# A vision tower on one core: the edge convolution runs two images ahead, its sum and statistics move to mid-step

**Trace summary.** One profiled execution on the slowest core, in us unless ns is written; L12 is line 12 of the kernel. 1 busy time (PEld: TensorE's weight loads), 2 busy tenths in 40 slices (PEclk: granted clock), 3 DMA queues, 4 the chain that ended last, 5 costly groups with the idle time before them and its releaser, 6 DMA issues.

```text
span 703.7 us, 13474 instructions
## 1 busy us (share of the span) xinstructions
PE 608.3 (86%) x3883; PEld 469.0 (67%) x3883; DVE 478.6 (68%) x1167; ACT 376.7 (54%) x1015; POOL 338.8 (48%) x316
## 2 busy tenths in 40 slices
PE   1478988989899898998997979889799999999892
PEld 0355665746657566575665968778579999987772
DVE  4446768679686896869874647575885555448885
ACT  3144545546455374554757567672555666544553
POOL 3471442715436263312364655747752333337773
PEclk9788999989999899899999999999999999999996
DMA  3310807135080440714001203415234555423443
GB/s 114 89 46 25 269 1 251 44 124 170 1 289 2 161 130 1 246 45 149 0 1 29 86 0 114 139 62 182 105 106 143 178 171 180 146 73 113 128 130 110
DMA packets 58925, 76.61 MB, mean 109 GB/s; under 512 B 7016, under 2 KB 50936, under 8 KB 58616
## 3 DMA queue, kind: packets, MB, share of 16 engines
q1 hardware_dynamic: 51192, 54.98, 25.0%
q0 software_dynamic: 7680, 20.98, 8.7%
HBM read 31.75 MB, written 44.04 MB: 108 GB/s over the span
## 4 chain that ended last, share of the span: by engine, by line
PE 42%; DVE 27%; ACT 11%; issue 10%; POOL 5%; DMA 3%; DVEq 0%; SPq 0%; ACTq 0%; POOLq 0%
PE bank L591 18%; PE bank L601 5%; POOL picked L577 5%; PE bank L635 4%; PE bank L699 4%; ACT prob L1051 3%; DVE root L1306 3%; PE bank L715 3%; DVE negmax L1393 2%; DVE root L1309 2%; PE bank L904 2%; PE bank L656 2%; DVE root L1311 2%; DVE pT L1399 2%; DMA picked<-xs,index 2%
## 5 line engine op out<-in xcount | busy, mean ns | idle before, releaser
L1051 ACT ACTIVATE prob<-bank,negmax 128x128 f32<-128x128 f32 (+1 forms) x256 | 105.0, 426 | 65.1 <-DVE negmax L1393 64.9
L699 PE MATMUL bank<-idf,prob 128*128 128x128 f32 x384 | 64.8, 293 | 14.7 <-ACT prob L1051 14.7
L1399 DVE COPY pT<-bank 128x512 f32<-128x512 f32 x96 | 65.5, 682 | 12.5 <-PE bank L699 12.5
L1393 DVE TENSOR_REDUCE negmax<-bank 128x2 f32<-128x512 f32 (+1 forms) x96 | 64.7, 680 | 3.8 <-PE bank L690 3.1
L570 POOL DMA_DIRECT2D xs<-tile_y x64 | 34.7, 541 | 67.2 <-issue 67.2
L553 POOL DMA_INDIRECT xs<-XR,index x48 | 48.4, 1009 | 30.1 <-DVE index L1587 16.4
L699 PEld LDWEIGHTS bank<-idf,prob 128*128 128x128 f32 x384 | 42.0, 144 | 28.6 <-ACT prob L1051 19.3
L450 POOL TENSOR_TENSOR qkr<-rcos,rsin 128x512 f32<-128x512 f32 x16 | 20.3, 1270 | 84.5 <-DVE rsin L1359 84.5
L690 PEld LDWEIGHTS bank<-QKT 64*128 64x128 f32 x256 | 35.4, 185 | 32.6 <-issue 32.6
L577 POOL DMA_INDIRECT picked<-xs,index x48 | 48.3, 1007 | 16.8 <-issue 15.0
L1051 ACT ACTIVATION_READ_ACCUMULATOR prob<-bank,negmax 128x1 f32 x256 | 54.0, 211 | 0.0
(11 more groups left out here) (206 smaller groups left out, 1657.6 us busy)
## 6 DMA issues: line engine op xcount, KB each, us to landing
xs<-pattern SPq DMA_DIRECT2D x6, 4224.0 KB, 14.7
xt<-xs SPq DMA_DIRECT2D x64, 128.0 KB, 2.2
xs<-tile_y POOLq DMA_DIRECT2D x64, 128.0 KB, 2.2
staged<-in_expertsT SPq DMA_DIRECT2D x17, 384.0 KB, 3.9
xin<-in_x SPq DMA_DIRECT2D x24, 256.0 KB, 7.1
result<-Hb SPq DMA_DIRECT2D x16, 128.0 KB, 2.0
xs<-pattern SPq DMA_DIRECT2D x1, 1280.0 KB, 11.2
w<-in_w1T SPq DMA_DIRECT2D x1, 1024.0 KB, 4.9
```

The costliest lines, as they stand in the source:

```text
L699: mm = pe.transpose(TP[n % 2][:, q * P:q * P + P], prob[:, n % 2, q * P:q * P + P], idf[:])
L1051: a = act.activation(prob[:, n % 2, h * keys:h * keys + keys], S[k][:, h * keys:h * keys + keys], ACT.Exp, bias=negmax[:, u, n, h:h + 1], ...
L1393: dve.tensor_reduce(negmax[:, u, n, 0:heads], S[k][:].rearrange("p (h k) -> p h k", h=heads), AX.X, ALU.max, negate=True).then_inc(sem["ne ...
L1399: dve.tensor_copy(pT[:, n // 3 % 2, 4 * (n % 3):4 * (n % 3) + 4], TP[n % 2][:].rearrange("p (q k) -> p q k", q=4)).then_inc(sem["pT_copied ...
```

**Starting point.**

| what | value |
|---|---|
| time, median of 3 runs | 706.83 us (705.84 to 711.61) |
| profiled execution, own time / span of its profile | 706.0 us / 703.7 us |
| busy over the span: TensorE / VectorE / ScalarE / GpSimd | 86% / 68% / 54% / 48% |
| chain that ended last: TensorE / VectorE / ScalarE | 42% / 27% / 11% |
| one step of the loop (135.15 to 178.90 us) | 43.75 us |
| TensorE busy in that step, granted clock | 39.52 us, 0.92 |

**Reference program.**

```python
# x: (8, 3, 256, 256); T = 256 tokens (image rows) of D = 256 per image, 16 heads
gray  = einsum('bchw,c->bhw', x, w)
edges = conv(gray, scharr, 'SAME')                 # two 3x3 filters
h     = abs(edges).sum(axis=1) / 2
x1    = layernorm(h)                               # the block's input
hn    = layernorm(x1) * norm1_w + norm1_b
Q, K, V = hn @ wq.T, hn @ wk.T, hn @ wv.T          # per head; Q and K get rotary terms
attn  = softmax(Q K^T / 4 + window mask) V
x2    = x1 + attn @ wo.T * ls1
...                                                # second norm, feed-forward, residual
h     = h + block(x1)
h     = h + experts(layernorm(h))                  # shared expert and top 4 of 16
```

**Change tried.** Convolution two images ahead.

In step i TensorE convolves image i+2 instead of i+1, after unit 0 as before. VectorE sums the edges of image i+2 and takes their statistics after unit 7 (`EDGE_AT`), and the first norms of image i+1, whose statistics are from the step before, come right after unit 0. The normalized tokens `x1` are written after unit 6 (`TOKENS_AT`) instead of 9. GpSimd and ScalarE make gray image i+3 in step i. The prologue now also holds the convolution of image 1 (between the V projection and the transpositions of Q and K), its edges, and gray image 2. Step 6 has no convolution any more, and the loops of TensorE and VectorE take one pair of steps less, which is written out.

```diff
             def conv(m, v):
                 pe.wait_ge(sem["gray_ready"], m + 1)
-                w(pe, sem["qkT_act"], 4 * m)
-                w(pe, sem["qkT_dve"], 4 * m)
+                w(pe, sem["rope_terms"], 6 * m if isinstance(m, int) and m == 1 else 0)
+                w(pe, sem["v_ready"], 2 * m if isinstance(m, int) and m == 1 else 0)
+                w(pe, sem["qkT_act"], 4 * (m - 1))
+                w(pe, sem["qkT_dve"], 4 * (m - 1))
...
-            def norm_turn(m):
+            def norm_turn(m, ahead):
+                if ahead:
+                    pe.wait_ge(sem["abs_ready"], 2 * (m + 1) + 1)
...
             # TensorE, turn_qk
+                    if isinstance(m, int) and m == 0:
+                        pe.wait_ge(sem["abs_ready"], 4)
...
             # TensorE, step
-                    if front and n == 0:
-                        conv(i + 1, 1 - u)
+                    if ahead and n == 0:
+                        conv(i + 2, u)
...
             # TensorE, prologue
             project_v(0)
+            conv(1, 1)
             for n in range(8):
                 turn_qk(0, n)
...
             # ScalarE, step
-                    if front and n == 0:
-                        edges(i + 1)
+                    if ahead and n == 0:
+                        edges(i + 2)
                     if gray_next and n == GRAY_AT:
-                        gray_high(i + 2, u)
+                        gray_high(i + 3, 1 - u)
...
             # ScalarE, prologue
+            edges(1)
             for n in range(0, 8, 2):
                 qkT_copy(0, 0, n)
+            gray_high(2, 0)
...
             # VectorE, step
                     if front and n == 0:
-                        edge_sum(i + 1)
-                    if front and n == 1:
                         first_norms(i + 1)
-                    if front and n == 1:
                         normalize_first(i + 1)
...
-                    if front and n == 9:
+                    if front and n == TOKENS_AT:          # 6
                         normalize_tokens(i + 1, 1 - u)
+                    if ahead and n == EDGE_AT:            # 7
+                        edge_sum(i + 2)
...
             # VectorE, prologue
+            edge_sum(1)
...
             # GpSimd, step and prologue
-                    make_gray(i + 2, u)
+                    make_gray(i + 3, 1 - u)
...
-                    gray_low(i + 2, u)
+                    gray_low(i + 3, 1 - u)
...
             for t in range(NT):
                 rope_low(0, t)
+            make_gray(2, 0)
+            gray_low(2, 0)
```

More of the change, by code:

```diff
@@ L70 @@
 NG = 4
+TOKENS_AT, EDGE_AT = 6, 7
 RAW_SLOTS = (3, 4, 5, 6, 8, 9, 10, 11)
@@ L477, in h2_low, with step @@
                                    ).then_inc(sem["h2T_low"], 1)
-            def step(i, u, front, tail, gray_next):
+            def step(i, u, front, tail, ahead, gray_next):
                 if gray_next:
-                    make_gray(i + 2, u)
+                    make_gray(i + 3, 1 - u)
                 if tail:
@@ L508, in _ @@
             pool.wait_ge(sem["ls2_applied"], 1)
-            step(0, 0, True, False, True)
+            step(0, 0, True, False, True, True)
             with pool.Fori(0, (NIMG - 4) // 2) as j:
[L511 to L514, removed]
+                step(2 * j + 1, 1, True, True, True, True)
+                step(2 * j + 2, 0, True, True, True, True)
+            step(NIMG - 3, 1, True, True, True, False)
+            step(NIMG - 2, 0, True, True, False, False)
             pool.wait_ge(sem["w1_high"], 1)
@@ L658, in turn_qk, with project_out @@
                 mm.then_inc(sem["qkT_done"], 1)
-            def project_out(l, front):
+            def project_out(l, ahead):
                 pe.wait_ge(sem["ao_ready"], 2 * (l + 1))
                 pe.wait_ge(sem["wo_scaled"], 1)
-                if front:
-                    pe.wait_ge(sem["abs_ready"], 2 * (l + 3))
+                if ahead:
+                    pe.wait_ge(sem["abs_ready"], 2 * (l + 4))
                 project(Fb[1], aoT, wo).then_inc(sem["wo_done"], 1)
@@ L738, in raw_column, with step @@
                 hidden_column(0, f, Fb[1][:])
-            def step(i, u, front, tail):
+            def step(i, u, front, tail, ahead):
                 for n in range(UNITS):
@@ L744, in step @@
                     if front and n == 4:
-                        norm_turn(i + 1)
+                        norm_turn(i + 1, ahead)
                     turn_probs(i, n)
@@ L750, in step @@
                         raw_column(RAW_SLOTS.index(n))
-                    if front and n == 0:
-                        conv(i + 1, 1 - u)
+                    if ahead and n == 0:
+                        conv(i + 2, u)
                     if tail and n == 2:
-                        project_out(i - 1, front)
+                        project_out(i - 1, ahead)
                     if front and n == 4:
@@ L775, in _ @@
             pe.wait_ge(sem["const_a"], 16 * len(first_constants))
-            norm_turn(0)
+            norm_turn(0, False)
             project_qk(0, 0)
@@ L784, in _ @@
             pe.wait_ge(sem["const_b"], 16 * len(later_constants))
[L785 to L789, removed]
+            step(0, 0, True, False, True)
+            with pe.Fori(0, (NIMG - 4) // 2) as j:
+                step(2 * j + 1, 1, True, True, True)
+                step(2 * j + 2, 0, True, True, True)
+            step(NIMG - 3, 1, True, True, True)
+            step(NIMG - 2, 0, True, True, False)
+            step(NIMG - 1, 1, False, True, False)
             def hidden_layer(b, columns):
@@ L1127, in _ @@
             act.wait_ge(sem["qkT_done"], 8 * NIMG)
-            step(NIMG - 1, 1, False, True, False)
+            step(NIMG - 1, 1, False, True, False, False)
             def hidden_layer(b, columns):
@@ L1487, in _ @@
                               ).then_inc(sem["wo_scaled"], 1)
[L1488 to L1492, removed]
+            edge_sum(1)
+            step(0, 0, True, False, True)
+            with dve.Fori(0, (NIMG - 4) // 2) as j:
+                step(2 * j + 1, 1, True, True, True)
+                step(2 * j + 2, 0, True, True, True)
+            step(NIMG - 3, 1, True, True, True)
+            step(NIMG - 2, 0, True, True, False)
+            step(NIMG - 1, 1, False, True, False)
             residual(NIMG - 1, 1)
```

**Predicted.** It took TensorE to set the pace through the convolution, then VectorE, whose late edge sum and roots leave TensorE dry. Steps 0 to 5 save 18 us, step 6 saves 7, the prologue costs 5: 20 less, 686 us, range 675 to 699.

**Effect.** Run time went up by 2.8%.

The changed kernel takes 724.72 us (median of 4 runs, 723.44 to 726.63) against 706.34 us before (median of 4 runs, 705.82 to 711.61): ratio 1.028, 95% interval 1.0227 to 1.0333. It is slower by 18 us.

What follows compares the result with a forecast made beforehand.

Steps and rivals of the forecast that it cites:

- The roots fit into the 4.69 us: Step's head: VectorE's roots, about 4 us, fill its wait for the edges; TensorE's 11.2 us become 6.7, 4.5 less per step.
- Edge sum and statistics, 2.0 us, move to mid-step: Both move to a stretch where VectorE is busy 19.53 of 21.20 us; 1.5 of their 2.0 us taken as lost.
- Net 3.0 us for each of steps 0 to 5: Loop steps 0 to 5: the head's 4.5 us gain after the 1.5 us loss, 18 us less in all.
- Step 6 about 7 us less: Last step, with neither convolution nor edge sum any more: about 7 us less.
- the prologue 5 us more: Before the loop: a convolution of some 5 us, partly in a TensorE gap, and gray image 2; together 5 us more.
- Nothing for the rows of image 3: Step 0: the sum has no term for loading image 3's rows; it names only gray image 2, in the prologue.
- The way to the other side: Mid-step: GpSimd's rotary operations stop moved tokens and statistics, 4 to 5 us per step, about 724 us; slower by over 1%: 0.05.

**Why the prediction was wrong.**

**The main cause of the 18 us is one wait at the pipeline's start.** With the convolution two images ahead, step 0 (from its convolution to the next) wants gray image 3 where it wanted image 2, but the load queue still asked for its rows only behind image 2's halo (the rows at the seam of its halves) and a prefill, a store of 4224 KB. GpSimd waited 20.56 us for them, ScalarE 16.18 us for GpSimd, TensorE 15.61 us for ScalarE, and step 0 took 59.33 us instead of 40.14. With the rows loaded one image earlier and nothing else changed, step 0 took 41.85 us and the kernel 706.55 instead of 724.72. The kernel before with that load order alone took 706.91.

Between the forecast of 20 us less and the measured 18 us more lie 38 us. Step 0 makes 22 of them (19.19 more where 3.0 less was forecast), steps 1 to 4 make 13 (0.82 more for 12 less), and what follows makes 4 (6.39 less for 10); the prologue was 1 us better than forecast.

The prediction's steps, in order:

- *The roots fit into the 4.69 us in which VectorE stood still for the edges, TensorE goes through without a gap, 4.5 us less per step.* This held: in steps 1 to 4 the Q and K projection ends 4.3 to 5.8 us sooner after the convolution's start, and in step 2 TensorE has no wait between the convolution and that end.
- *Edge sum and statistics, 2.0 us, move to mid-step; 1.5 us of them are lost.* This failed in size. The stretch from the projection to the next convolution grew by 4.5 to 5.8 us in steps 1 to 4, and not by 1.5; in step 2 it went from 21.2 to 27.0 us. The moved work there, with the tokens, held VectorE for some 5 us ahead of its first copy of turned (transposed) Q. TensorE waited 3.56 us for that copy, and its clock was 0.87 over the stretch where it had been 1.00. The sum priced the work by its own length, and not by what stands behind it in VectorE's list.
- *Net 3.0 us for each of steps 0 to 5, 18 us.* Steps 1 to 4 came out 0.82 us longer together, and step 0 19.19 us longer.
- *Step 6 about 7 us less, the prologue 5 us more.* The prologue held, 4.38 more before step 0's convolution. Step 6 held in part: from step 5's convolution to the end it is 6.39 less, 1.37 of it in step 5, so 5.0 for the 7.
- *Nothing for the rows of image 3.* This is the step that failed most. The sum counted gray image 2 in the prologue, but that step 0 now wants image 3, and when its rows arrive, stood in it at nothing and without a reason. It made GpSimd stand 20.56 us in step 0. The trace of the kernel before gave a warning: there these rows, requested at 69.23 behind a prefill, let GpSimd start at 87.16, 34.6 us after step 0's convolution had begun.
- *The way to the other side: GpSimd stops the moved work in mid-step, about 724 us.* The time matches by chance. The stretching was there, tokens 1.69 us instead of 0.73 and edge sum 1.81 instead of 0.69, but the head gave back its full gain, and steps 1 to 4 were 0.82 us slower in all; the wait in step 0 made the 18 us. With tokens and edge sum behind GpSimd's rotary work, and the rows loaded early, they took 0.73 and 0.68 us, steps 1 to 4 took 38.5 to 38.8 us each, and the kernel 681.52 us.

The stretched edge sum agrees with the Trainium skill, "SBUF — State Buffer", section "Who interferes with whom": a VectorE instruction with two SBUF inputs contends with a GpSimd instruction that reads SBUF, and the order of issue decides which of the two is held up. The edge sum has two such inputs: 1.81 us beside GpSimd's rotary subtraction, 0.68 behind it.

Some things stay open. Moving the tokens and the edge sum back changed both their order before VectorE's copies and their overlap with GpSimd; no run parts the two, though of the 5 us the stretch is 2.1 (1.69 - 0.73 and 1.81 - 0.69). How much of the late arrival of image 3 is due to the prefill ahead of it, and how much to the halo that it waited for, was not tried. The moved work set back without the early loads was not run. The early loads also leave a smaller wait in step 0: TensorE stands 2.3 us for image 2's halo, in the changed kernel and with the loads early.

**What to carry to other kernels.**

When a stage of a software pipeline is moved one step ahead, move its loads one step ahead too, and look at the first step by itself: the loop may have slack where the start has none. A wait in an engine's list also holds what stands behind it, as ScalarE's 16.18 us here held TensorE for 15.61. So price moved work by what it delays, and put it behind the operations that others wait for. Two faults hid a good idea here: the same change with the loads and the place mended took 681.52 us, 25 us below the kernel before.

**What the runs showed of the hardware.**

The rows of an image that are requested directly behind a prefill of 4224 KB on the same queue came late both before and after. In the kernel before, GpSimd started 17.9 us after the request (69.23 and 87.16), in the changed kernel 16.3 us after it (61.76 and 78.06).

VectorE's moved work and GpSimd's rotary subtractions were both longer beside each other: tokens and edge sum took 1.69 and 1.81 us, the four subtractions 5.55 us. Apart, in the kernel with the moved work set back, they took 0.73, 0.68 and 5.00 us.

The granted clock went with TensorE's gaps. It was 0.92 to 0.96 in steps 1 to 4 before and after, where TensorE had waits such as those of 1.50 and 3.56 us, and 1.00 in all of them in the kernel where the longest wait for a Q and K copy was 0.64 us. There TensorE was busy 36.4 to 36.5 us per step, against 38.1 to 39.5 before, for the same work.
